# Graph and attention layer on 50,000 rows: the waits between the first two sweeps, and the place of the scores and parameters in the second sweep's drain

### Which function is being tuned?

```python
xn = layernorm(x)                                   # x: 50000 x 256
msgs = embed_table[node_z][src] * ((edge_attr @ W_dist + b_dist) * cut)
agg = segment_sum(msgs, dst, 50000)
gnn = concat([xn, agg], 1) @ W_comb + b_comb
q, k, v = heads(rmsnorm(xn, g_pre) @ w_qkv)         # linear attention
context = einsum(softmax_over_rows([mem_k, k]), [mem_v, v])
mix = rmsnorm(context applied to softmax(q) @ w_out + b_out, g_out) + xn
x1 = x + gnn + mix
xl = layernorm(x1)
weights = xl @ wr + br                              # one score per row
sel = the 24999 rows of highest score
y = gelu(xl[sel] @ w1 + b1) @ w2 + b2
out = x1 + xl + (y * weights at the rows sel)
```

### Which lines change?

`stage_a_done` goes. SyncE starts the loads of the second sweep when the last block has been normalised, multiplied for the keys and summed, and all stores of `xs_tab` have landed; GpSimd starts the gathers when the last scatter into `agg_tab` has landed; TensorE waits for `g_g` and the last contribution. `idx_b`, which lay in space shared with the first sweep, gets space of its own. `selection_constants` runs in VectorE's last step of the first sweep instead of behind `g_g`. Scores of the first 368 of 392 columns (92 blocks) are computed at the end of step NB + 2 of the second sweep, their parameters at the end of step NB + 3 (NB = 98); the last 24 columns stay where all were.

```diff
+        idx_b = sb("idx_b", [P, 4, J], I32)
...
-        idx_b = lb(4, J, dt=I32)
...
-            sp.wait_ge(stage_a_done, 1)
+            sp.wait_ge(normed, NB)
+            sp.wait_ge(keys_ready, NB)
+            sp.wait_ge(sums_ready, NB)
...
             pool.wait_ge(added, 16 * NT)
-            pool.wait_ge(stage_a_done, 1)
...
+            SCORED = (NB - 6) * J
+            def scores(lo, hi, rows=P):
+                chain(v.scalar_tensor_tensor(t_cmp[0:rows, lo:hi], stat2[0:rows, lo:hi, 0], wr_sum[0:rows, 0:1], dot2[0:rows, lo:hi], ALU.mult, ALU.subtract))
+                chain(v.tensor_tensor(t_cmp[0:rows, lo:hi], t_cmp[0:rows, lo:hi], stat2[0:rows, lo:hi, 1], ALU.mult))
+                chain(v.tensor_scalar(w_all[0:rows, lo:hi], t_cmp[0:rows, lo:hi], -1.0, br_c[0:rows, 0:1], ALU.mult, ALU.add))
+            def parameters(lo, hi):
+                r = stat2[:, lo:hi, 1]
+                chain(v.tensor_scalar(t_cmp3[:, 0, lo:hi], r, 1.0, None, ALU.add))
+                chain(v.reciprocal(t_cmp3[:, 1, lo:hi], t_cmp3[:, 0, lo:hi]))
+                v.tensor_copy(stat2[:, lo:hi, 2], w_all[:, lo:hi])
+                return v.tensor_tensor(r, r, t_cmp3[:, 1, lo:hi], ALU.mult)
...
             def step_a(s):
+                if s.i is None and s.base == NB + 2:
+                    selection_constants()
...
-            v.tensor_tensor(g_g[:], g_f[:], gout_r[:], ALU.mult)
-            selection_constants()
+            v.tensor_tensor(g_g[:], g_f[:], gout_r[:], ALU.mult).then_inc(g_ready, 1)
             dve.wait_ge(added, 16 * NT)
             for k in range(4):
                 dve.wait_ge(xs_stored[k], 16 * len(range(k, NB, 4)))
-            v.tensor_copy(small[:, 5:6], small[:, 4:5]).then_inc(stage_a_done, 1)
...
+                if s.i is None and s.base == NB + 2:
+                    scores(0, SCORED)
+                if s.i is None and s.base == NB + 3:
+                    parameters(0, SCORED)
...
-            chain(v.memset(w_all[:, COLS - J:COLS], LOWEST))
-            chain(v.scalar_tensor_tensor(t_cmp, mean, wr_sum[:, 0:1], dot2[:], ALU.mult, ALU.subtract))
-            chain(v.tensor_tensor(t_cmp, t_cmp, r, ALU.mult))
-            v.tensor_scalar(w_all[:, 0:COLS - J], t_cmp[:, 0:COLS - J], -1.0, br_c[:, 0:1], ALU.mult, ALU.add)
-            chain(v.tensor_scalar(w_all[0:TAIL, COLS - J:COLS], t_cmp[0:TAIL, COLS - J:COLS], -1.0, br_c[0:TAIL, 0:1], ALU.mult, ALU.add))
+            v.memset(w_all[:, COLS - J:COLS], LOWEST)
+            scores(SCORED, COLS - J)
+            scores(COLS - J, COLS, TAIL)
...
                 if at == 6 * PACE:
-                    chain(v.tensor_scalar(t_rr, r, 1.0, None, ALU.add))
-                    chain(v.reciprocal(t_cmp, t_rr))
-                    v.tensor_copy(stat2[:, :, 2], w_all)
-                    v.tensor_tensor(stat2[:, :, 1], r, t_cmp, ALU.mult).then_inc(params_ready, 1)
+                    parameters(SCORED, COLS).then_inc(params_ready, 1)
...
-            pe.wait_ge(stage_a_done, 1)
+            pe.wait_ge(contrib_ready, NT)
+            pe.wait_ge(g_ready, 2)
```

More of the change, by code:

```diff
@@ L303, in graph_layer @@
         rel_v = lt(COLS)
-        t_rr = lt(COLS)
         hot_d = lt(COLS, 2, REL, dt=F16)
@@ L396, in graph_layer @@
         added = sem("added")
-        stage_a_done = sem("stage_a_done")
         g_step = sem("g_step")
@@ L1273, in _ @@
             dve.wait_ge(factors_ready, NB)
-            mean, r = stat2[:, :, 0], stat2[:, :, 1]
             few = P * COLS - K_SEL + 0.5
             cnt3 = small[:, 32:35]
-            chain(v.memset(w_all[:, COLS - J:COLS], LOWEST))
-            chain(v.scalar_tensor_tensor(t_cmp, mean, wr_sum[:, 0:1], dot2[:], ALU.mult, ALU.subtract))
-            chain(v.tensor_tensor(t_cmp, t_cmp, r, ALU.mult))
-            v.tensor_scalar(w_all[:, 0:COLS - J], t_cmp[:, 0:COLS - J], -1.0, br_c[:, 0:1], ALU.mult, ALU.add)
-            chain(v.tensor_scalar(w_all[0:TAIL, COLS - J:COLS], t_cmp[0:TAIL, COLS - J:COLS], -1.0, br_c[0:TAIL, 0:1], ALU.mult, ALU.add))
+            v.memset(w_all[:, COLS - J:COLS], LOWEST)
+            scores(SCORED, COLS - J)
+            scores(COLS - J, COLS, TAIL)
             fk, take, neg, odd, whole = (small_i[:, k:k + 1] for k in range(5))
```

### What did one profiled run look like?

How to read it: one execution, slowest core, us unless ns; L and a number is a source line. 1 busy time by engine, 2 the same in 40 slices (tenths; PEclk the granted TensorE clock), 3 DMA queues, 4 the chain that set the end, 5 groups by cost and what they waited for, 6 DMA issues and landing times.

```text
span 2877.4 us, 71388 instructions
## 1 busy us (share of the span) xinstructions
PE 2569.7 (89%) x18109; PEld 1934.9 (67%) x18109; DVE 2258.5 (78%) x7475; ACT 1535.9 (53%) x4099; POOL 1848.6 (64%) x1496
## 2 busy tenths in 40 slices
PE   5499999999969999999999923699999999999997
PEld 1377777777758888888888812366666666666665
DVE  7488888888759999999999977566767667676673
ACT  0277777777727888888888840222323233232331
POOL 1266666666668888888888810465566665666663
PEclk9699999999989999999999955799999999999999
DMA  8866666666579999999999911233232222323221
GB/s 268 86 194 188 191 189 192 191 193 190 160 168 236 249 244 246 243 243 246 246 247 243 239 41 16 56 78 71 73 79 75 73 76 71 79 75 76 74 72 47
DMA packets 336450, 433.32 MB, mean 151 GB/s; under 512 B 179629, under 2 KB 257774, under 8 KB 336254
## 3 DMA queue, kind: packets, MB, share of 16 engines
q1 hardware_dynamic: 204382, 290.33, 33.4%
q0 software_dynamic: 106624, 128.86, 23.2%
q10 hardware_dynamic: 25376, 13.31, 2.5%
HBM read 251.42 MB, written 155.23 MB: 141 GB/s over the span
## 4 chain that ended last, share of the span: by engine, by line
PE 56%; DVE 20%; issue 12%; ACT 6%; DMA 3%; DVEq 2%; POOL 0%; SPq 0%; ACTq 0%; POOLq 0%
PE bank L1445 51%; DVE area L1206 5%; ACT area L844 3%; PE bank L1503 3%; DVE area L1185 3%; DVE area L1195 2%; DVE area L1260 2%; PE bank L1487 2%; DMA area<-area 2%; DMA slot_tab<-area 1%; DVE area L1289 1%; ACT area L752 1%; DVE area L1173 1%; DVEq L469 1%; DVEq L470 1%
## 5 line engine op out<-in xcount | busy, mean ns | idle before, releaser
L658 POOL DMA_INDIRECT area<-agg_tab,area x392 | 626.2, 1597 | 120.7 <-issue 90.0
L869 ACT ACTIVATE area<-bank,b_c 128x512 f32<-128x512 f32 x392 | 269.5, 688 | 721.0 <-PE bank L1445 721.0
L1445 PE MATMUL bank<-area,w_s 128*128 128x512 bf16 x2352 | 519.8, 381 | 38.6 <-DMA area<-area 36.8
L1445 PE MATMUL bank<-w_s,area 128*128 128x256 bf16 x4704 | 521.4, 273 | 0.0
L1445 PEld LDWEIGHTS bank<-w_s,area 128*128 128x128 bf16 x4704 | 460.3, 98 | 63.5
L689 POOL DMA_INDIRECT area<-layer_out,area x196 | 206.6, 1054 | 397.8 <-issue 225.8
L1445 PEld LDWEIGHTS bank<-area,w_s 128*128 128x128 bf16 x2352 | 227.6, 98 | 320.0 <-issue 44.4
L1445 PE MATMUL bank<-area 128*128 128x257 f32 (+5 forms) x1693 | 293.6, 346 | 61.0 <-DVE area L978 28.9
L1445 PEld LDWEIGHTS bank<-area 128*128 128x128 f32 (+4 forms) x1693 | 218.6, 168 | 119.7 <-DVE area L978 41.3
L1445 PE MATMUL bank<-wc_s,area 128*128 128x256 bf16 (+1 forms) x2352 | 276.2, 275 | 16.4 <-DVE area L1185 16.4
L1393 DVE TENSOR_TENSOR area<-area 128x512 bf16<-128x512 f32 x392 | 271.4, 692 | 13.4
(11 more groups left out here) (299 smaller groups left out, 5059.9 us busy)
## 6 DMA issues: line engine op xcount, KB each, us to landing
area<-in_x SPq DMA_DIRECT2D x194, 512.0 KB, 4.4
xs_tab<-area SPq DMA_DIRECT2D x98, 512.0 KB, 3.3
area<-xs_tab SPq DMA_DIRECT2D x98, 512.0 KB, 6.7
layer_out<-area SPq DMA_DIRECT2D x97, 512.0 KB
agg_tab<-area ACTq DMA_DIRECT2D x1, 12800.0 KB, 58.7
area<-agg_tab,area POOLq DMA_INDIRECT x392
area<-layer_out,area POOLq DMA_INDIRECT x196
area<-row_tab,area POOLq DMA_INDIRECT x196
```

The source lines that it names most:

```text
L658: g.indirect_dma_start(x_r[:, k, j], None, agg_tab, bass.IndirectOffsetOnAxis(ap=idx_b[:, k, j:j + 1], axis=0), bounds_check=TABLE - 1, co ...
L869: sc.activation(h_f[:, m % 4], psum[2 + m % 4][:], ACT.Gelu_apprx_tanh, bias=b1_c[:, m:m + 1]).then_inc(h_act, 1)
L1445: return t_.matmul(o, lhs, rhs, start=first, stop=last)
```

### How long did it take before?

| what | before |
|---|---|
| median of 3 runs | 2880.81 us |
| the profiled execution's own time | 2879.14 us |
| its span in the trace | 2877.4 us |
| busy: TensorE, VectorE, ScalarE, GpSimd | 89%, 78%, 53%, 64% |
| mean granted TensorE clock | 0.955 |
| first sweep, about | 80 to 796 us |
| second sweep, about | 806 to 1686 us |
| search and list, about | 1686 to 1792 us |
| third sweep, about | 1792 to 2877 us |

### What happened to the run time?

Change in run time: -0.48%.

The kernel with the change takes 2867.78 us (median of 6 runs, 2863.89 to 2872.42) against 2880.93 us before (median of 6) on the same chip. The ratio is 0.9952 with a 95% interval of 0.994 to 0.9964, which is 10 to 17 us less. On another chip, in five rounds, the whole change took 2861.34 us against 2874.09 us, ratio 0.9953 (0.994 to 0.9967). Both kernels were faster on that chip by about as much, so times are compared only within a chip. The forecast was 2866.7 us, 14.1 under before.

The account below looks back on a forecast made before the run. The second sweep was taken as bound by VectorE, 97% busy, or the full DMA engines. Terms of -10.8, +0.2, -1.2, +1.0 and -3.3 summed to -14.1 us, so 2866.7 us, range 2861 to 2873.

Parts of the forecast that it names:

- The head start of 10.8 us: Between the sweeps: SyncE issues loads at about 795.6 instead of 806.4, and everything behind shifts by 10.8 us.
- The last scatter of the first sweep: Ahead of GpSimd's first gather: it lands at about 798.5, before the index list at 799.2.
- the second sweep would keep the head start: Second sweep: VectorE 97% busy, DMA share 1.0; either as limit starts equally earlier, so the 10.8 us shift is kept.
- The constants: End of the first sweep: their 3.5 us fit into VectorE's 3.49 us wait ahead of its last sum, costing at most 0.2.
- The scores of 368 columns: In the drain: about 2.1 us of scores fit into 3.85 us idle.
- The parameters: In the drain: about 4.0 us overrun 2.52 us idle and meet GpSimd's two weight subtractions; 1.0 us charged.
- The score pass behind the sweep: Behind the second sweep: shrinks from 2.44 us to six short operations of 0.2 us, 1.2 us saved.
- The loop that builds the one-hot operands: One-hot loop, paced by VectorE: four parameter operations of 4.25 us need about 0.9 for 24 columns, 3.3 us saved.
- The sum of 14.1 us: Whole kernel: -10.8 + 0.2 - 1.2 + 1.0 - 3.3 = -14.1 us, so 2866.7 us.
- The way to slower that was named: Second sweep: different phase of loads, gathers and stores lengthens each of 98 blocks by 0.2 us, 19.6 in all; slower 0.03.

Follow-up runs that it names:

- the drain's part alone: Scores of 368 columns in step NB + 2 and their parameters in NB + 3, passage as before, against the kernel before: 2874.27 us against 2875.27, ratio 0.9998.

### Why was the prediction right, and where it was off?

The main cause of the gain is the earlier first gather. Before, the last sum of the first sweep was followed by the attention matrices, 3.5 us of constants, and only then the loads of the second sweep; GpSimd's first gather started 15.3 us after the last sum and the first addition of block 0 at 28.4. With the change these are 5.5 and 17.5 us. With this part of the change alone the kernel took 2866.48 us against 2875.27, a ratio of 0.9968, and with only the gathers held back again the gain fell to 6 us (2869.58 against 2875.27).

The head start of 10.8 us was predicted from the distance between the last sum and the first load, and 10.9 was measured. The last scatter of the first sweep was judged to be no limit, and it wasn't: GpSimd's wait ended with the list of indices.

That the second sweep would keep the head start was predicted because VectorE was 97% busy and the DMA engines full, and whichever was the limit would start earlier. (Between 900 and 1640 us VectorE is busy for 706.3 of 740 us, 95%; the 97% is that of 860 to 900 us.) The shift was kept, less 0.67 us. But this step named the pacing loosely, and GpSimd, whose queue it left out, is the one whose start counted. With loads and TensorE early and only the gathers held back by 6.0 us, the last block came 4.8 us later than with the whole change, and 5.7 us later for 5.8 us of holding when compared on one chip. The gain fell from 13.5 to about 6 us. From the first gather to the last block's additions it took 857.1 to 858.5 us in all eight traces of this study, one for each kernel and one more for the whole change. So early loads and an early TensorE were worth nothing that shows against this spread of 1.5 us, beyond what the gathers need; the sweep runs at the pace of the loop that GpSimd's gathers belong to. In it GpSimd waits for other engines for only 14.6 of 740 us, as the groups of GpSimd between 900 and 1640 us of the kernel before show:

```profile
L658 POOL DMA_INDIRECT area<-agg_tab,area x347 | 554.9, 1599 | 93.3 <-issue 78.6 <-DVE area L1197 14.6
L668 POOL TENSOR_TENSOR area<-area 128x512 f32<-128x512 f32 x86 | 136.0, 1581 | 0.0
```

The gaps of 78.6 us are put down to issuing, not to a wait. Whether its queue alone sets this pace, or the full DMA engines or VectorE with it, wasn't tried.

The constants were predicted to fit into VectorE's wait ahead of the last sum, at 0.2 us or less; they cost under 0.1. With them put back behind the second matrix the kernel took 2861.90 us against 2861.34 on the same chip, and the last block's additions came 863.6 us after the last sum against 864.0. Moving them gained nothing that shows, as the waits no longer lead over them.

The scores of 368 columns, 2.1 us, fitted into an idle time of 3.85 us, as predicted. The parameters were charged 1.0 us for overrunning their gap and meeting GpSimd's weight subtractions, a suspicion read from an operation on 8 columns that took 3.53 us. The last operation of the refinement that follows them starts 14.46 us after the last block's first addition instead of 13.45: 1.0 us lost. The loss beside the subtractions isn't new: before, they lengthened two operations on 8 columns to 3.53 and 3.73 us, after the change the parameters' copy and product. With the subtractions left out the copy of 368 columns fell from 3.48 to 0.50 us, the product from 4.39 to 0.81, and the first counting round came 6.5 us earlier. The Trainium skill, "SBUF — State Buffer", section "Who interferes with whom", says that a VectorE instruction with two SBUF inputs contends with a GpSimd instruction that reads SBUF, that copies can too in a two-port mode, and that the later one is blocked until the other ends; the trace agrees, as the copy begun at 1664.37 ended at 1667.85 and GpSimd's first subtraction at 1667.49, and the product with its two inputs, begun at 1667.69, ended at 1672.08 and the second subtraction at 1671.41.

The score pass behind the sweep saved 0.95 us where 1.2 had been predicted: it went from 2.44 to 1.49 us, since six chained operations on 20 and 4 columns still need 0.25 us each. The loop that builds the one-hot operands, left with the parameters of 24 columns instead of 392, saved 3.5 us where 3.3 had been predicted. Up to the first counting round the score pass's gain and the parameters' loss nearly cancel, with 0.06 us left; behind it 3.46 us are gained.

The sum of 14.1 us stands against 13.8 in the stages of the trace, 13.8 and 13.5 by the two ratios and 13.2 and 12.8 by the medians. As the interval reaches from 10 to 17 us, so close a match is in part luck: in one trace the terms were off by up to 0.7 us each, with both signs. What isn't settled is the drain's share in the time: with the drain's part alone the kernel took 2874.27 us against 2875.27, ratio 0.9998 (0.9989 to 1.0008), though its trace shows 3.5 us less between the first counting round and the placing of the list. The way to slower that was named, a different phase of transfers that lengthens each block, cost 0.67 us over 98 blocks in the trace after the change and 1.4 in the one from the other chip, not 19.6.

### What carries over to other kernels?

At a passage between two sweeps, find the queue that paces the second one and release that queue by the buffers that it really needs; in this kernel, releasing loads and matmuls early brought nothing beyond that, and small work moved off the old path was worth nothing once the wait no longer led over it. When work is put into a gap of VectorE, look at what GpSimd does there: an operation that meets a long elementwise one of GpSimd can last until that one ends, here 3.5 and 4.4 us instead of 0.5 and 0.8. A gain of 0.1% can be exact to 0.1 us in the stages of a trace and still not show in a median whose runs differ by 5 us.

### What did the runs show of the hardware?

Short VectorE operations in the steady second sweep are held too. An operation on 128 x 4 elements, which takes 160 ns at its shortest, has a median of 1052 ns before. Between 900 and 1640 us each of its 86 rows starts inside a GpSimd product of 1.58 us and ends 0.03 to 0.08 us after that product, however early in it the operation began; the short ones are those that began near its end. VectorE's timeline of before and then GpSimd's:

```profile
872.09 1.50 DVE L1214 TENSOR_SCALAR area<-area 128x4 f32<-128x4 f32 x1
```

```profile
871.98 1.57 POOL L668 TENSOR_TENSOR area<-area 128x512 f32<-128x512 f32 x1
```

VectorE's busy time counts the holding, so part of its 706.3 us of 740 in that sweep isn't work: the 86 operations took 71.3 us, where 160 ns each would be 13.8.

Block 0's gathers also land sooner when they start longer after their loads. From the start of its fourth gather to the first addition, which waits for it, it took 4.0 us with the gathers held, 5.4 to 6.4 in the kernels with early loads and gathers, and 7.5 and 7.7 in the two that leave the passage as it was. That the loads' own traffic makes the difference wasn't tried.
